# An attention and expert block: the order of each engine written out in place of a planner

### What does this kernel compute?

```python
xn = _layernorm(x, axis=-1)
# attention: H, KV, D = 16, 4, 128
qkv = x @ w_qkv.T
q, gate = jnp.split(qg, 2, axis=-1)
q = _rope(_layernorm(q, q_norm_w, q_norm_b), cos, sin)
k = _rope(_layernorm(k, k_norm_w, k_norm_b), cos, sin)
scores = jnp.einsum('bhqd,bhkd->bhqk', q, k) / math.sqrt(D)
attn = jax.nn.softmax(jnp.where(causal, scores, -jnp.inf), axis=-1)
out = jnp.einsum('bhqk,bhkd->bhqd', attn, v)
out = out * jax.nn.sigmoid(gate)
out = out @ w_o.T
# experts
top_vals, top_idx = jax.lax.top_k(x_flat @ w_router, 2)
h = jnp.square(jax.nn.relu(jnp.einsum('nc,ecd->ned', x_flat, w_fc)))
y = jnp.einsum('ned,edc->nec', h, w_proj)
x = x + attention + experts
```

### What was edited?

The planner, its costs and its due times are gone. The list of steps in each queue stays. For each engine a string now gives the sequence, one letter for one step: the letter names the queue from which the next step is taken. A second string gives the bank of each PSUM result in the order in which TensorE fills them. The functions that emit the instructions are the same.

```diff
-SCORE_BANKS = {1: (0, 1, 2), 2: (0, 1, 2), 3: (0, 1, 2, 3), 4: (0, 1, 2, 3)}
-OTHER_BANKS = {1: (1, 2, 3, 4), 2: (3, 4), 3: (4,), 4: (4,), "any": (0, 1, 2, 3, 4)}
...
-HANDOVER = {"pe": (0.0, 0.2), "act": (0.28, 0.15), "dve": (0.2, 0.13), "pool": (0.3, 0.16), "sp": (0.2, 0.2)}
...
-BEGIN = [4.36, 32.9, 50.6, 39.96, 9.9, 26.58, 41.54, 17.1, 36.65, 69.46, 20.35, 39.2, 39.91, 55.0, 87.1, 99.04,
...
-DUE = {"table": 42.61, "qkv": -42.78, "rope": -12.87, "turn": -307.03, "v_lo": -73.08, "gate": 9.23,
...
+QUEUES = {
+    "pe": {"A": "pe XT", "B": "pe L", "C": "pe rank", "D": "pe QKV", "E": "pe G", "F": "pe turn", "G": "pe GT",
+           "H": "pe OUT", "I": "pe S", "J": "pe PT", "K": "pe PV", "L": "pe MOE"},
+    "act": {"A": "act consts", "B": "act XT", "C": "act L", "D": "act route", "E": "act ids", "F": "act w",
+            "G": "act wg", "H": "act wo", "I": "act QKV", "J": "act turn", "K": "act gate", "L": "act og",
+            "M": "act S", "N": "act PT", "O": "act O", "P": "act fc", "Q": "act MOE"},
+    "dve": {"A": "dve wr", "B": "dve stats", "C": "dve norm", "D": "dve XT", "E": "dve logit", "F": "dve route",
+            "G": "dve w", "H": "dve wg", "I": "dve wo", "J": "dve rope", "K": "dve v", "L": "dve turn",
+            "M": "dve gate", "N": "dve out", "O": "dve og", "P": "dve S", "Q": "dve PT", "R": "dve fc",
+            "S": "dve MOE", "T": "dve ids", "U": "dve comb"},
+    "pool": {"A": "pool", "B": "pool ln", "C": "pool x", "D": "pool sc", "E": "pool rope", "F": "pool y"},
...
+ORDERS = {
+    "pe": ("ADEAADAFAAFADDIIBIAIJBBAKJBBFKFBDDIIBIIEJJGEBFFDKIIIDIKJJHGKJJEFFKDDIIKKIIJJHGEFKFJJDDIIIKHIIIKKJJGIIEJF"
...
+           "JKGKJJIIJKIIJKKJKHJJKKJEKJJKKGJKJKJKKKHH"),
+    "act": ("GBGFFIIKABBBBJJBBIIHMMCNMMCNBOBCJJKIIMMEOMMCNKNKJJKLIOMIMMOMNNNJNLJOIIMMKKMOMNNKJJLKNNIIMOMMMMOMNNLNMJMJ"
...
+    "dve": ("BCGHDHGGBGBBCCBJKDDJJCDDALLDDCPPKJPPJEQJQDEMDLLEIPPKJPPJMJNEQQLLOFPFFPPKPJJQQJNMNQLOLQFFPKPJJPPJMQNQNFLL"
...
+BANKS = ("33241004230124013240132301430132410321042302340324103102320412032013401210241320134234120413120343124012"
...
-        add("sp", ("x_load", n), 0.5, [], 0, 128 * (last - first))
+        add('sp', ('x_load', n))
...
-        add("act wo", ("wo_hi", g), 0.95, [("wo_load", g), ("OUT", g - 1, T - 1) if g else None], at)
+        add('act wo', ('wo_hi', g))
...
-def plan_program():
...
-            key = (now if start <= now + DUE["window"] else start, when)
-            if best is None or key < best[0]:
-                best = (key, queue, step, engine, max(start, now))
...
-        _, queue, step, engine, start = best
...
+def engine_orders():
+
+    queues = program_queues()
+    engines, bank_of, prior, held = {}, {}, {}, {}
+    for engine, order in ORDERS.items():
+        rest = {letter: iter(queues[queue]) for letter, queue in QUEUES[engine].items()}
+        engines[engine] = [next(rest[letter]) for letter in order]
+    for step, b in zip((step for step in engines["pe"] if step[0] in FREED_BY), map(int, BANKS)):
+        bank_of[step], prior[step], held[b] = b, held.get(b), step
+    return engines, bank_of, prior
 
...
-    order, bank_of, prior, _ = plan_program()
+    order, bank_of, prior = engine_orders()
```

More of the change, by code:

```diff
@@ new lines @@
+ORDERS = {
+    "pe": ("ADEAADAFAAFADDIIBIAIJBBAKJBBFKFBDDIIBIIEJJGEBFFDKIIIDIKJJHGKJJEFFKDDIIKKIIJJHGEFKFJJDDIIIKHIIIKKJJGIIEJF"
+           "KFKJJKIIIDDIJKHJIIKJJIIKCFKKFJJKIIIGDDIIJHIJIKKIKJJKEFKGJJFKDIIDIKJJHEIKJKKIIIKJJGEIFFJKJKJKJIIIIKDIIIDK"
+           "KJJHIIJJKKIIIFFJJKKKJGIJKDJKIIIJJHIIDIJKKKIIIJJKEKIJIFKJKJFKJIIIJJDIIIDKKGIIIJEJKKKIJKKJHIJIFJKKJFKGJIII"
+           "KKIJJIIKHKJDKJJDIIKIIJJKKIJKJIEKJJFFKJGKKIDIIKIKHJJDIIIIJJKKKJKJIIIIKJJEIIKIIFJJKKFJKKGIIIJIJEKIJIIJKHIK"
+           "JDIJIKKJDKJIIKJKKJJIKIIIFJJKKFJKJKGJKKJIIIJIKHJIIKIIKJJDKKJJDKJKJKIJGKIIJJKKIJHKIIEIIFJJKKFKJKIIIJIJEKIK"
+           "JIJIJIKKKJKIJIIJJKKDJIKJDKIIIIJJKKJGKJKJKKJHJLKKJJLEJJKKFFDDIIKIIJLKKKJJGFFDDIIIKHIKEJLGJFFDKIIIDKIJJLHG"
+           "EEJKHJKFFDDILIKKIIGJJFFDDIIKKIJJHIILEIKKJJGLIIFJKKFJKJDIIIJDKKIKIHILJIJIEJGFKFJKJDDIKIEJHIIILKKIJKIJIJFF"
+           "KJKDDJJIIIJGEKIIHKLIIKJJKKJIFKJJKKJKFDDJGJKIJIIIHKKIIIKKLIIJJGIIEIJJFKKJKFJJKDIIIIDJJKHIIKKJKIIIIJJLKKJI"
+           "KJKIJFKKKJFJGDIIIJDIJIKHJIIKLKIIKJJIKLIIFJJKKKJJFEIIIIJGKKIIJHKJDIJIDJKKKEJIJKILKKJJIGIFKFJJKKKJKHIJLIII"
+           "KJJKLIIIIDKJIJDJIEIIKJKKLIIKIIJJFKKJJGFKKIJJLIIIKJKJHIILIIDJJKIDKKKIJEJKIIJLKJKKJIJGKIIIFJJKKFJKDJIIIDKI"
+           "KJJHIIIIKLJIIJKKIJKJLIJEKJIIIIFKJKKJFKJIIGKILKJJIKKJJKHJJIIIIKJKLIIKJIIJJKKLJJKKEIJKKIJIIKJEGJKKJKJLKKJJ"
+           "HLKJKDKJDJKEJKJLKJJKFFDDIIJKIIJKKKJGKLEFFDDIIHJKIILGJEFFKDDIIIHIJJKLJGJKKFFDDIIHIJJKKEIGFKFDDIIHIIIJJKEI"
+           "JJKKILIFJFKKKJDJJIDIIGEILIKHJIIJKIKFFJKKGJJDIIDIJHIIKEIIKKKJJIFGJJKKFJDKDIKIJLJIIHJIKIKJJKKEGIJIFFKDDJKI"
+           "IIJJIKKIIEJIHIKIJJKKIJIIKFJJKKJFKJIDIIIDJJIGKIIEKIHIJKKJIKLIIJJKKFFJKJKKJGIJIJKIHIIIDKIJDIIKKJJLKKKJJIIG"
+           "KJJLKJIFKJKKJFHKJJIIIIDJJIIDKKEKJJKKJKIIIJJIGKKIIJFFKJKJKKJIIIILJJKKLIIIIKKJLIIIHIJJDJIIJDIIKKEJKKEJKFFJ"
+           "KKJJKJGKJIIIIJHKKJILJKJKILIIKKKLIIGIIJJDIIJDIIKJJHKKEKJJKFFJKKJDIIJJKIDIJJKKKIIIIJLKKIJIJIKJJKIKKJJILIII"
+           "KJJKFKJJFKKJLIIGIIJJEIKKIIHIKLKJKJILIIIJJKKKJILIIJIGKKJJEKKJJKHLJJKKJKJLKEJDDJKKJLKJJKKFFDDIIIIKJKGJELFF"
+           "DDIIKHIKJIGLEJFFKDIIDHIIJKJLGEJKJFFDDIIKIHIKKJLJGEKFJJFKDDIIIHIKKLGJIIJIEIFJKKFJJIDIKIJDKHIKKLIIGJJIEIFJ"
+           "KKFJKIIJDIIDHIJLIJKKKJIIFJKFJKKIGDJDIIJKHEIIJKJIKJKKJLGIIJJKKFKJJKFDIDIIIEJJKKHIILIIIJJKIIIKFFJJKKJKJDII"
+           "IIDJJIGIKIKEJKHIILKJKKKJJLIIIKJJKFFJKKJGKIIJJIDKJIIIKJHKJDKKIIJJIIKJKJEIIJFKKFKGIJDIJJIKIHJIIDKJKKIJKIJJ"
+           "KKIJGIJKJKKHIIJKFFKKJJIDIIIDKJJEIIIKIJEJKKIJIIIKJKLIIIIFJJKKKJFDIJIIIJDKKGIIIKIHJKIJEIIJLIJKKJKKJJKLJIII"
+           "KJKIJFKKJJKFGKJIIIIJJKHJJKKDJIIJDIIKEKIKKJKJIIIJKKJLIIJGIIJFKKKFJKJHJIIIIKJKJKKIJJIIJIKKJKIJJKIKJKKJJIKI"
+           "JKGKJJIIJKIIJKKJKHJJKKJEKJJKKGJKJKJKKKHH"),
+    "act": ("GBGFFIIKABBBBJJBBIIHMMCNMMCNBOBCJJKIIMMEOMMCNKNKJJKLIOMIMMOMNNNJNLJOIIMMKKMOMNNKJJLKNNIIMOMMMMOMNNLNMJMJ"
+            "NNKOKMIINMMMNMNNMOMDJJNNMMMLIIOMMKMNNOMMNNKJMNJNILKINNOMMKMNMONNMMLJNMNMJNNKKMMMIOIMMNNMNMMMONJJNNMMMNLN"
+            "KNINMMMOIMMMNNNNMMMKONJMNMJNMNKMMIMIMNNMMLOKNMNNMNNOMJMNMJNNMKMMLNOEMNMNINNMIMNMNMONNMKNMJNMJLNMIKMOMMNN"
+            "IMNNMMMNNMMMMMNNKOJNNJMMNMMLNMNMMKKNNMMNOMMINNIMNNMMNMMNOJNNNJNMMNLMMNKNMMMONMNNMMINNFINMNONLMNNMMMMNKJN"
+            "MNMJMNMOPKNNMGMMMNNKPNMMMNFNNNOMINGMNMMMNMNMNLNMNMONNQINNKQKQNJJNIIMMNMMQONNJJLIIKMOMHOMMNKQNJJLPIOMMKNP"
+            "ONIMMQQLKKKNNOJJIIMOQMNNJJMIMLIKNMMNOMQPMMONKMNQJNMMJQPLNNOIMNIMMOKMMNQNMNMKJMJLNNIIKPMMKONMMQNMMNOJPJNM"
+            "MNINKIMMLKMMNNOQQNMMNNJONMMNNKJIINLNOMMMNMMQOMMMNNLMKNMMNJNMJNNIPKIMOMNPNMMMMNNMNOQNMMNNJMMMJNNLIMONIMMN"
+            "MMMNQQMNMNMQOJNNMMNJMKKNMMLPNMNOMNIMIMPNNKKNNQMMOMNNLJJNNMMNNMQQOMMNMMQNMINMNIMMKKMMNNMMPQONNJMMNMNJNNPL"
+            "MQQMNNMMMQMIONIMMNMNKNKNQPNMONMNMMLJNNJPNMMMINMIFMNMNMMMMNOMQQNNMQNMMMMKNKJNMNOMJNNMLPMNNQNNMMMPMNNMMNOM"
+            "MNQQNNQMMNKNNMMNKOMNGMMNPKNNLQMNNKPFQGQNONINIKNNQNNJJIIMMNMNMONKQPLJKJIIOMMPNHOMMQQLNJJKIKOIMMMNNOMNQNJJ"
+            "LIIMMOKNNOMKJJPLIIMMMKNNPMMONKNMMQOJNJMMNKNNIIMMLKOMMQNQMMNOJJNMMNNLKIIMMMMNOKMMONNJNMMJNLINKINMOMQNMMNN"
+            "NOMMKLJJMMNNPIINMMMNKOKNMMMNPMMNNMOJNNMJNNMMIMIMMKLNMKMOMNNNMMMQNNOJNMMJMNNLNKMMMNIMMNOIMNNMQQMMNONNLNQN"
+            "JNMNMMJNNOMMPIMINNMKPNNMNMKONMMMLNNJMJNNMMONQNMNMMMQQMMMMNQNMMNIMMINMNOPKKMNKNMNJPNNJMNNLKOMNNQMMMNNQQMM"
+            "MMOQLNMMIMNMNIMNMNMMPNNJJKKONNIPNNIFMMNNMMNMMMMNNQONNMMMNNMQQMNNMJNMMJNNQLMOKMMNNMKQPMNMMNMQPQNMMMMONNQN"
+            "MMNNLGMMKNNKQNPNNGONFPQQNKIINNQNNJJIIMMMNMOKKNQJJPLIIMMOOPMHNMLQJQJKKNIIMMONMMONQKKNNJLJIIOMMMOMPNQNKJJN"
+            "NLKIIOMPOMMMQLQMNNMJNMMJNNKIOKINMMOMMQNMMNLJNMMJNKKNMIPMIOMNQNMMMONJNJNMMPLNIIMMNOMNMNKNOKNMQQMNNMJMNJNL"
+            "IIOKKMMMNNMMQMMMMNNOJNMNJMMNNKIPMIMMLNNPOKMMMNNQNNMMMOQQNNMMNMJJNLNOMNMMINKMMNNIOMNNNMMNMKJJMMMLNNKNIMNO"
+            "MMINMNNMMNNONLNMNMMNMJJNMNMIOIMNMNMMKKNMKMMMNNNMMMOMQJNMMMNJNIMNKIMNMMLMMMMPNNKMNOQNNNNMMMMNQQPNONJMMNMM"
+            "JNLNKNNNNMMIOMMIMNNMMKMNNNMMNOMQMNJLNMMJMNMNNKNMNMMNMONNMNMNNMMNNNONMMNNLMMNNMNMMMNNNOKKNNNNNLOL"),
+    "dve": ("BCGHDHGGBGBBCCBJKDDJJCDDALLDDCPPKJPPJEQJQDEMDLLEIPPKJPPJMJNEQQLLOFPFFPPKPJJQQJNMNQLOLQFFPKPJJPPJMQNQNFLL"
+            "OFQQPPKJPJPNPPJQFNPPQOQLLFMFFFPPQFPQPKJJNQQPPJQPPFFFQLLFFFMPPFNQQOPPJPFKPJPQQPJQQFNFFLMFQLNFFPFQFOKJPPJQ"
+            "QPJQNPPNQQFPPQLQMLPPPPQQOPPPKJJQQNPPJQQPPLQPLQNMQPQOQPPPNQPPKPJJQQPPPQJQPPQLQLQMPQPPPPPKJQQNOPPPQJQJQNQP"
+            "PPQLQLQMPPPQNOQPPNPQQQQPKPJPJQPQJQQPPQLLNQQMPPPOPNQQKPPPPQQJJQQPPPPJPPQQPPLQQLGQPPNPPQOQMPPPQQNPQPQPQKJQ"
+            "PPQJJQQPPLQPQPLQQNQOMPPPPQQNPQPPPQQQQGKQJQNQJPPOQPPJNQPPQPPQLQLMQPPPPRQQHPQTPPQPQGPQQPGRQQPPQQPPPPQHQNQQ"
+            "OMQNQQSKJQQJJSQLLQPPJKPPJQMJQNLLOQPPJJNPKPJNQQLLORPPPMTSPIQRKJNNJQMOJNSQQLLPKJJPJNPLLPQQMPPOKJQPNQPTJPSP"
```

(173 more changed lines are left out.)

195 lines of the change are left out of this document (17 added, 178 removed), and 22 rows, old and new, of the table BEGIN.

### What did one profiled run look like?

One profiled execution on the slowest core, in us unless ns is written; L12 is line 12 of the kernel. 1 busy time (PEld: TensorE's weight loads), 2 busy tenths in 40 slices (PEclk: granted clock), 3 DMA queues, 4 the chain that ended last, 5 costly groups with the idle time before them and its releaser, 6 DMA issues.

```text
span 1534.4 us, 29715 instructions
## 1 busy us (share of the span) xinstructions
PE 1501.5 (98%) x10589; PEld 1380.6 (90%) x10589; DVE 1304.1 (85%) x3037; ACT 1152.4 (75%) x3017; POOL 364.7 (24%) x502
## 2 busy tenths in 40 slices
...
DMA packets 45124, 78.82 MB, mean 51 GB/s; under 512 B 4784, under 2 KB 30896, under 8 KB 44784
## 3 DMA queue, kind: packets, MB, share of 16 engines
...
...
## 4 chain that ended last, share of the span: by engine, by line
PE 86%; DVE 8%; ACT 3%; issue 2%; DMA 1%; POOL 1%; SPq 0%; DVEq 0%; ACTq 0%; POOLq 0%
PE bank L1392 45%; PE o_bank L1392 22%; PE pt_bank L1467 14%; PE bank L1445 2%; PE bank L1488 2%; DVE t_same L1266 1%; DVE pT_lo L1316 1%; ACT probs L1017 1%; DVE bank L1299 1%; DVE t_same L1262 1%; ACT pT_hi L1036 1%; DVE neg_chunk_max L1302 1%; DVE sumsq L1234 1%; DVE t_same L1250 1%; PE bank L1509 1%
## 5 line engine op out<-in xcount | busy, mean ns | idle before, releaser
L1017 ACT ACTIVATE probs<-bank,neg_max 128x512 f32<-128x512 f32 (+3 forms) x640 | 400.0, 635 | 100.8 <-DVE neg_max L1309 61.5
L1316 DVE TENSOR_TENSOR pT_lo<-pt_bank,pT_hi 128x512 fp32r<-128x512 f32 (+1 forms) x576 | 369.5, 655 | 87.4 <-ACT pT_hi L1036 82.9
L1036 ACT ACTIVATE pT_hi<-pt_bank 128x512 fp32r<-128x512 f32 (+1 forms) x576 | 326.7, 579 | 119.7 <-PE o_bank L1392 59.3
L1392 PE MATMUL o_bank<-pT_hi,v_hi 128*128 128x256 f32 x1088 | 331.8, 305 | 0.4 <-DVE pT_lo L1316 0.3
L1467 PE MATMUL pt_bank<-ident_rows,probs 128*128 128x128 f32 x2176 | 313.3, 273 | 2.5 <-DVE pT_lo L1316 1.5
L1392 PE MATMUL o_bank<-pT_hi,v_lo 128*128 128x256 f32 x1088 | 307.2, 282 | 0.0
L1392 PE MATMUL o_bank<-pT_lo,v_hi 128*128 128x256 f32 x1088 | 306.6, 282 | 0.0
L1302 DVE TENSOR_REDUCE neg_chunk_max<-bank 128x1 f32<-128x512 f32 (+1 forms) x384 | 244.8, 651 | 58.7 <-PE bank L1392 58.1
L1467 PEld LDWEIGHTS pt_bank<-ident_rows,probs 128*128 128x128 f32 x2176 | 252.1, 140 | 25.2 <-DVE pT_lo L1316 3.8
L1392 PE MATMUL bank<-kT_hi,qT_hi 128*128 128x512 f32 (+3 forms) x640 | 242.7, 379 | 0.7 <-ACT probs L1017 0.6
L1392 PE MATMUL bank<-kT_hi,qT_lo 128*128 128x512 f32 (+3 forms) x640 | 231.2, 361 | 0.0
...
## 6 DMA issues: line engine op xcount, KB each, us to landing
...
```

The source lines that it names most:

```text
L1017: act.activation(probs[:, u, h % 2, first:first + width], bank("scores", g, t, h, c)[:, 0:width], ACT.Exp, bias=neg_max[:, u, h % 2:h % 2 ...
L1036: act.activation(pT_hi[:, n % PT_RING, 0:width], pt_bank[n % 2][:, 0:width], ACT.Copy)\
L1316: dve.tensor_tensor(pT_lo[:, n % PT_RING, 0:width], pt_bank[n % 2][:, 0:width], pT_hi[:, n % PT_RING, 0:width].bitcast(F32), ALU.subtract) ...
L1392: ins = pe.matmul(out_ap, s, m, start=(start and done == 1), stop=(stop and done == last))
```

### How long did it take before?

| | before |
|---|---|
| median of 3 runs | 1535.41 us (1534.39 to 1536.03) |
| profiled execution, its span | 1534.4 us |
| TensorE busy (matmul) | 1501.5 us, 98% |
| VectorE busy | 1304.1 us, 85% |
| ScalarE busy | 1152.4 us, 75% |
| GpSimd busy | 364.7 us, 24% |
| granted TensorE clock, mean | 0.996 |

### What happened to the run time?

Change in run time: -0.77%.

| | before | after |
|---|---|---|
| median | 1535.23 us | 1523.41 us |
| lowest to highest, 4 runs each | 1534.39 to 1536.03 | 1522.81 to 1523.55 |
| ratio, 95% interval | | 0.9923 [0.9909, 0.9937] |
| profiled execution, its span | 1534.4 us | 1521.5 us |

The account below looks back on a forecast made before the run. The prediction took TensorE to bound the kernel, busy 1501.5 of 1534.4 us. Start 3 to 5, middle 2 to 4 and end 1 to 2 us gave 6 to 11, taken as 9: 1526 us, range 1513 to 1537.

Parts of the forecast that it names:

- what a new order can move: Whole kernel: only TensorE's 32.9 us of idle time and the small stretch of busy time that goes with late operands.
- the start: First 40 us: taking Q and K from PSUM ahead of the w_o conversion on ScalarE wins 3 to 5 us.
- the middle: The 1,450 us between start and end: full, only about 9 us idle, so reordering wins perhaps 2 to 4 us.
- the end: Last 45 us: moving some of VectorE's 0.5 us accumulations from between the probability evictions wins 1 to 2 us.
- The way it could have been slower: Full middle: fixed order blocks engines behind late operands, few hundred times, losing about 8 us; 1541 us; slower 0.14.

### Why was the prediction right, and where it was not?

**The main cause.** The kernel became 11.8 us faster, from 1535.2 to 1523.4 us, because TensorE waits less often and less long for operands and PSUM banks that its neighbours finish late. A stall is here a step that began over 0.15 us later than the step before it usually lets it. In the traces the stalls after the first 60 us fell from 64 with 24.8 us to 39 with 11.5 us: 10.6 us less for a bank whose last reader was late, and 2.7 us less for a late operand. In 20.7 of the 24.8 us, and in 9.6 of the 11.5, the instruction that ended last was VectorE's. The stalls fell by 13.3 us, against 12.9 us between the two spans, and all other excess over the usual step times stayed as it was (81.3 and 81.7 us of smaller excess, and 24.0 us in the first 60).

**What was right.** The forecast was 1526 us, faster, and the time lies in its range of 1513 to 1537. It named what a new order can move: TensorE's idle time, and the busy time that goes with late operands. The rest of the excess stayed where it was. That the sum came so near is luck: of the forecast 9 us the start was to give 3 to 5 and gave nothing, and the middle was to give 2 to 4 and gave about 12.

**The size of the full middle: wrong.** The forecast gave the 1,450 us between the start and the end 2 to 4 us, since only about 9 us of idle time lay there (9.6, as the stretch taken for the end runs 0.6 us past the span). The lead of the new kernel, by how much earlier it had done the same work on TensorE, was 0.0 us at 43 us, -0.3 at 349, 4.1 at 779, 9.2 at 1212 and 12.3 at 1469: the middle gave all but 0.6 us of the gain. The failed step is reading what a stretch can give from its idle time. From 40 us to 1490 us before, and over nearly the same work to 1477.6 us after, the idle time fell from 9.6 to 3.3 us, more than the forecast counted on, and the busy time by another 6.1 us, from 1440.4 to 1434.3. For a stall does not show as idle in full: of the 24.8 us of stalls before, 11.8 were shown as idle, and 21 of the 64 stalls, of up to 0.24 us each, showed none. The Trainium skill, "Perfetto Trace Analysis", section "Identifying the Most-Contended Engine", says that the share of busy matmul time is not a good measure of how close TensorE is to its roofline, the best rate it can reach. The trace agrees: it shows 98% before and after, though the kernel became 11.8 us faster.

**The start: wrong.** The forecast took 3 to 5 us from the first 40 us, because ScalarE stood behind the transfer of w_o and then took Q and K only after converting it. The start gave nothing. With that one conversion moved behind the takes in the old kernel, it took 1535.0 us against 1535.4: Q itself was finished by TensorE only at about 17.5 us, so the wait for w_o held the takes up by only 0.2 us and the conversion by 1.1. With the conversion moved, VectorE's normalisation, which fills this stretch (VectorE was busy 18.5 of 20 us), began 0.9 us earlier, and 0.4 us of that was left at 43 us. With the old orders to 300 us and the new ones behind, the kernel took 1522.0 us: the new start is not needed for the gain, and without it the kernel is 1.4 us faster. The chain of waits had named the blockage, but not how soon the next wait behind it would have ended.

**The end: too large.** It was given 1 to 2 us for moving VectorE's accumulations; the lead grew by 0.6 us behind 1469 us, and the accumulations still stand between the evictions of the probabilities on the chain of waits.

**The way it could have been slower.** The forecast feared a fixed order made for other durations, with an engine behind a late operand a few hundred times. The new orders, taken together, have fewer such places, but the danger is real. With the new TensorE order and banks beside almost unchanged old orders of the other engines, the kernel took 1703.9 us, with 237 stalls of 183.9 us.

**Which part of the change does it.** No single part alone was found to do it. Nine banks exchanged in the old order took 2.7 us of waits from five projections, and the time stayed (1535.2 us against 1535.4): at the longest of them the next product waited instead. Putting back the orders of GpSimd and of the transfers in the new kernel cost 5.0 us (1528.4 us). In the trace 2.4 us of it lie at one place, where rstd, the factor that VectorE needs to finish a rotation, stood behind an indirect store that waited for ScalarE. In the old kernel the same place held TensorE up by 1.4 us for another reason: VectorE waited 0.6 us for a product of scores and took a tile of probabilities ahead of the rotation. The new orders up to 768 us with the old ones behind took 1532.7 us and kept in the trace the 4 us won by then. So the gain is a sum of local exchanges on engines that fit each other. Not separated: GpSimd's order from that of the transfers, ScalarE's from VectorE's, and the choice of the five banks from the time at which their readers finish, beyond the nine exchanges.
